# A decoder layer on one core: row sums all on GpSimd, first keys and values moved ahead, ternary clipping on ScalarE

## Chip, core and metric

The kernel runs on one core of a Trainium2 chip. Its time is in device microseconds from the start to the end of one execution. Before the change it took 1395.22 us (median of three runs, 1392.93 to 1395.46).

## The reference

One decoder layer with normalisation behind each part, batch 4, 512 positions, width 512, all in f32:

```python
# self-attention: query is (L=4, N=512, E=512), so the softmax runs over the 4 batch rows, causal
q, k, v = (split_heads(query @ w.T + bias) for each of the three)      # 16 heads of 32
ctx = softmax(where(causal, q @ k.T * scale, -10000)) @ v
x = layernorm(x + ctx @ out_proj.T + out_bias)
# cross-attention to 1024 positions of ctx: 16 query heads, 4 key/value heads
scores = Q @ K.T / sqrt(32) + slope * (key position - query position); masked
x = layernorm(x + (softmax(scores) @ V) @ Wo)
# feed-forward with quantised weights and activations
wq = clip(round(w / mean|w|), -1, 1) * mean|w|                          # ternary
x = layernorm(x + h_bitlinear(silu(bitlinear(x, w_gate)) * bitlinear(x, w_up), w_down))
```

## The kernel before

Three blocks of instructions follow each other, each with its own streams for the five engines, and each starts when all engines are through with the one before: `self_attention`, `cross_attention`, `feed_forward`. Engines wait for each other by semaphores that count finished instructions; each engine works through its stream in order.

**Self-attention** goes over four tiles of 128 positions (`tile`, i = 0 to 3), each with four rows (b = 0 to 3). `row(i, b)` on VectorE adds the bias to the three projected banks (L344), which frees them, then computes scores, probabilities and the context of one row (L356 to L372), with one exponential on ScalarE (L203) in the middle. TensorE's order in a turn is: project row 0, transpose the four contexts of the tile before (L291), project row 1, the four output products of the tile before (L300), project rows 2 and 3. ScalarE copies each transposed context (L212) before the next can be transposed. `norm` on VectorE adds each output (L380), takes statistics and writes x. The two output banks are freed by L380, so TensorE's third output waits for the first add. After the last turn TensorE does `transpose(3)` and `output(3)`.

The three feed-forward weights are made ternary beside this, in 16 chunks of 128x1536 in a ring of four buffers `w_raw`. In tiles 0 and 1 ScalarE sums magnitudes (L226). In tiles 2 and 3, the two turns of a hardware loop, each turn rounds and clips eight chunks in four pairs. `round_weights` on ScalarE does three activations per chunk that add a large number (L234). `clip_weights` on VectorE does two passes per chunk: subtract and minimum (L411), then maximum into bf16 integers (L416). GpSimd issues the store of each chunk (L186) and the load of the next one (L169). ScalarE's stream in a turn is: copies of the transposed contexts of the tile before, pair (0, 1), exponential of row 1, standard deviation (L219), pair (2, 3), exponential of row 2, pair (4, 5), exponential of row 3, pair (6, 7). VectorE's stream is: rows 0 and 1, pair (0, 1), `norm`, pair (2, 3), row 2, pair (4, 5), row 3, pair (6, 7).

**Cross-attention** has 16 groups, four batch elements times four key/value heads (`i`, with `b = i // 4`, `g = i % 4`). A group has 32 slots, one for each pair of a key tile kt (8) and a query head j (4). In a slot TensorE makes one score tile (L897) into one of two banks, and ScalarE takes its exponential (L787) into a ring of six pairs of tiles. Beside that TensorE makes 16 maxima tiles for the next group (L886; in slots 0, 1, 3, 4, 6, 7 and so on), which VectorE reduces (L966), and the products with the values (L910). The rest of TensorE's work is cut into pieces that `cross_period` puts into slots: T (transposes of x), K, V and Q (projections), ext (transposed maxima), den (row sums) and out (output projection). `evict` on ScalarE and `low` on VectorE take the results. Keys and queries are kept as a high and a low part; SyncE copies these parts by DMA into stacked tensors (`stack_keys`, L643 and L645; `stack_queries`, L652, twelve DMAs a group), from which scores and maxima are made.

The row sums of the probabilities: GpSimd adds the tiles of key tiles 0 to 6 (L736, 12 adds of 128x1024 a group), multiplying the context of the group before by the inverse sums in between (L718). Then TensorE sums `acc` over its partitions, four products tiled by columns (L854), in slot 6 of the next group, and adds key tile 7 with four more (L859) in slot 7. GpSimd starts the next group's sums when this is done. In the last group GpSimd sums only up to key tile 4 and TensorE does the rest.

At the start of this block come the jobs in FIRST: four T, two K, two Q, two V, one ext. Of these the second Q and the two V are filled in between the 16 maxima of group 0. SyncE first issues the mask, the constant rows of queries and keys (1 MB and 4 x 128 KB) and `wo` (1 MB), then the store of the converted mask (L634), and waits for the mask's store and the constants before the first `stack_keys`.

**Feed-forward** goes over 16 tiles; the change doesn't touch it.

## Time and profile before

| | before |
|---|---|
| median of three runs | 1395.22 us (1392.93 to 1395.46) |
| profiled execution, its own time | 1396.24 us |
| its span, first to last instruction | 1394.4 us |
| mean granted TensorE clock | 0.948 |
| busy: TensorE | 1200.9 us (86%) |
| busy: VectorE | 859.3 us (62%) |
| busy: ScalarE | 623.5 us (45%) |
| busy: GpSimd | 687.4 us (49%) |
| self-attention ends, cross-attention starts | 319 us |
| cross-attention ends, feed-forward starts | 1024 us |

The profile is of one execution. In its rows PE is TensorE, PEld its weight loads, DVE VectorE, ACT ScalarE, POOL GpSimd and SPq the queue of SyncE; L with a number is a line of the kernel. A timeline row has the start in us from the span's start, the busy time in us, engine, line, instruction, output<-inputs, their shapes, the count (x), and in brackets the idle time before it with what ended it. Names of self-attention tensors begin with a_, of cross-attention with c_, of feed-forward with f_. An f32 product of TensorE is two passes, and each counts.

### The profile page before, as it was taken

Reading aid. Unit: us, or ns where it says so; the run is one execution under the profiler, and the core shown is the slowest. Engines: PE = TensorE matmul, PEld = TensorE weight load, DVE = VectorE, ACT = ScalarE, POOL = GpSimd, SP = SyncE. Lnnn points to the kernel's source line nnn. Section 1 sums busy time; section 2 is a strip of 40 time slices with the busy share of each in tenths; the row PEclk is TensorE's granted clock in tenths of the full one; section 3 lists DMA queues with packets and bytes.
Section 4 is the critical chain, followed back from the end, with each engine's and each line's share of the span. In section 5 each row is a group of like instructions: output and inputs, shape, how many; then the busy total and the mean of one; then the engine's idle time right before and its main releaser. Section 6 shows DMA issues by size and latency. Waiting matters only on the chain. (4 is left out here: it accounts for less than half of the span.)

```text
span 1394.4 us, 15101 instructions
## 1 busy us (share of the span) xinstructions
PE 1200.9 (86%) x5394; PEld 598.8 (43%) x5426; DVE 859.3 (62%) x1075; ACT 623.5 (45%) x1048; POOL 687.4 (49%) x390
## 2 busy tenths in 40 slices
PE   6989797855889999999999999989857888888875
PEld 2434343322534454444544445434214554554553
DVE  0758587872746566665567655655066776776762
ACT  0243223221255545465544655536423555556644
POOL 1010010100168877676787766677615645645652
PEclk9999798977899999999999999999978999999997
DMA  9465152415130111101130010140020000000000
GB/s 333 141 257 186 37 196 99 165 45 122 35 95 24 46 36 47 50 24 47 35 95 24 24 39 20 35 143 2 1 65 0 9 16 16 8 16 16 8 16 23
DMA packets 43736, 90.53 MB, mean 65 GB/s; under 512 B 6328, under 2 KB 22588, under 8 KB 43088
## 3 DMA queue, kind: packets, MB, share of 16 engines
q1 hardware_dynamic: 33904, 53.88, 13.3%
q0 software_dynamic: 6048, 32.25, 6.3%
q10 hardware_dynamic: 3712, 3.48, 0.7%
q8 instruction: 42, 0.69, 0.2%
q14 instruction: 30, 0.25, 0.1%
HBM read 59.15 MB, written 12.47 MB: 51 GB/s over the span
## 5 line engine op out<-in xcount | busy, mean ns | idle before, releaser
L966 DVE TENSOR_REDUCE c_mx<-c_ps_mx 128x1 f32<-128x1024 f32 x256 | 305.3, 1213 | 182.4 <-PE c_ps_mx L886 180.8
L787 ACT ACTIVATE c_probs<-c_ps_s 128x512 f32<-128x512 f32 x512 | 295.2, 599 | 267.8 <-PE c_ps_s L897 255.4
L736 POOL TENSOR_TENSOR c_acc<-c_acc,c_probs 128x1024 f32<-128x1024 f32 x156 | 365.7, 2379 | 9.7 <-ACT c_probs L787 8.9
L897 PE MATMUL c_ps_s<-c_q,c_k 128*128 128x512 f32 x512 | 276.2, 561 | 27.5 <-DMA c_q<-c_top 14.7
L278 PE MATMUL a_ps_qkv<-a_w_qkv,a_xT 128*128 128x512 f32 x384 | 179.1, 628 | 15.2 <-DMA a_xT<-in_xT_t 8.1
L897 PEld LDWEIGHTS c_ps_s<-c_q,c_k 128*128 128x128 f32 x512 | 94.4, 190 | 199.4 <-ACT c_probs L787 127.9
L886 PE MATMUL c_ps_mx<-c_k,c_q 101*128 101x512 f32 x512 | 169.1, 412 | 11.1 <-DMA c_q<-c_q_lo 9.5
L736 POOL TENSOR_TENSOR c_acc<-c_probs 128x1024 f32<-128x1024 f32 x32 | 75.3, 2378 | 207.9 <-PE c_ps_job L859 149.4
L910 PE MATMUL c_ps_pv<-c_probs,c_v 128*32 128x512 f32 x1024 | 138.1, 612 | 0.9 <-ACT c_probs L787 0.9
L278 PEld LDWEIGHTS a_ps_qkv<-a_w_qkv,a_xT 128*128 128x128 f32 x384 | 77.1, 203 | 113.2 <-issue 96.3
L886 PEld LDWEIGHTS c_ps_mx<-c_k,c_q 101*128 101x128 f32 x512 | 97.5, 195 | 49.9 <-issue 17.8
L186 POOL DMA_DIRECT2D w_quantized<-a_w_ints x16 | 9.9, 620 | 152.7 <-DVE a_w_ints L416 151.7
L1307 PE MATMUL f_ps_u<-up_later,f_xqT 128*128 128x512 bf16 x255 | 68.4, 391 | 17.8 <-DVE f_h L1409 17.6
L1409 DVE TENSOR_TENSOR f_h<-f_ps_u,f_act_g 128x512 f32<-128x512 f32 x64 | 44.3, 692 | 63.8 <-PE f_ps_u L1307 37.5
L1299 PE MATMUL f_ps_g<-ctxT,f_xqT 128*128 128x512 bf16 x241 | 65.2, 392 | 13.3 <-ACT f_act_g L1205 10.8
L169 POOL DMA_DIRECT2D a_w_raw<-in_w_ffn x32 | 19.8, 620 | 111.0 <-ACT a_w_raw L226 96.5
L1213 ACT COPY f_hT<-f_ps_job 128x512 f32<-128x512 f32 x64 | 37.4, 587 | 82.6 <-PE f_ps_job L1317 82.6
L1177 POOL TENSOR_TENSOR f_var<-f_moments,f_eps 128x1 f32<-128x1 f32 x16 | 15.5, 966 | 117.6 <-DVE f_moments L1447 117.6
L344 DVE TENSOR_TENSOR a_qkv<-a_ps_qkv,a_b_qkv 128x512 f32<-128x512 f32 x48 | 31.1, 686 | 67.6 <-PE a_ps_qkv L278 37.6
L300 PE MATMUL a_ps_o<-a_w_out,a_cxT 128*128 128x512 f32 x128 | 62.0, 643 | 11.3 <-DVE a_y L380 11.3
L1168 POOL TENSOR_TENSOR f_mix_b<-f_h 128x1024 f32<-128x1024 f32 x16 | 37.5, 2345 | 61.9 <-DVE f_h L1422 61.9
L973 DVE RECIPROCAL c_rden<-c_rden 128x171 f32<-128x171 f32 (+1 forms) x45 | 54.5, 1214 | 19.9 <-ACT c_rden L759 19.9
(161 smaller groups left out, 1736.5 us busy)
## 6 DMA issues: line engine op xcount, KB each, us to landing
a_w_raw<-in_w_ffn POOLq DMA_DIRECT2D x32, 768.0 KB, 6.3
ctxT<-in_ctxT SPq DMA_DIRECT2D x4, 2048.0 KB, 9.1
c_q<-c_q_hi SPq DMA_DIRECT2D x128, 64.0 KB
w_quantized<-a_w_ints POOLq DMA_DIRECT2D x18, 384.0 KB, 2.8
c_k<-c_k_hi SPq DMA_DIRECT2D x32, 128.0 KB
c_q<-c_q_lo SPq DMA_DIRECT2D x64, 64.0 KB
out<-f_res SPq DMA_DIRECT2D x16, 256.0 KB, 2.0
a_w_qkv<-in_w_qkv SPq DMA_DIRECT2D x3, 1024.0 KB, 11.5
```

The costliest lines, as they stand in the source:

```text
L278: last = nc.tensor.matmul(slot(i, n), xT[:, k, b, :], w_qkv[:, k, w * D:(w + 1) * D], start=k == 0, stop=k == KT - 1)
L300: last = nc.tensor.matmul(ps_o[b % 2][:], cxT[:, b, k, :], w_out[:, k, :], start=k == 0, stop=k == KT - 1)
L736: nc.gpsimd.tensor_tensor(to, old, pair_tile(n), ALU.add).then_inc(summed, 1)
L787: nc.scalar.activation(exp_tile(n), ps_s[n % 2][:], ACT.Exp).then_inc(exp_done, 1)
L886: n = nc.tensor.matmul(ps_mx[m % 2][:, c * S:(c + 1) * S], q[0:MX_ROWS, g, j, t * P:(t + 1) * P], k[0:MX_ROWS, g, c * S:(c + 1) * S], star ...
L897: nc.tensor.matmul(ps_s[n % 2][:], k[:, g, kt * P:(kt + 1) * P], q[:, g, j, :], start=True, stop=True).then_inc(s_done, 1)
L910: n = nc.tensor.matmul(ps_pv[DH * j:DH * j + DH, :], v[:, b % 2, kt, DH * g:DH * g + DH], exp_tile(HPG * cell + j), start=kt == 0, stop=kt ...
L966: nc.vector.tensor_reduce(out=mx[:, i % 2, m:m + 1], in_=ps_mx[m % 2][:], axis=AX.X, op=ALU.max).then_inc(mx_taken, 1)
L973: nc.vector.reciprocal(rden[:, cut], rden[:, cut]).then_inc(inverted, 1)
L1299: i = nc.tensor.matmul(ps_g[:], xqT[:, p, k * P:(k + 1) * P], w_gate[:, k, c * D:(c + 1) * D], start=k == 0, stop=k == KT - 1)
L1307: i = nc.tensor.matmul(ps_u[:], xqT[:, p, k * P:(k + 1) * P], w_up[:, k, c * D:(c + 1) * D], start=k == 0, stop=k == KT - 1)
L1409: nc.vector.tensor_tensor(h[:, p, c * D:(c + 1) * D], ps_u[:], act_g[:, c % 2, :], ALU.mult).then_inc(h_ready, 1)
```

## The change

It has three parts.

1. **Row sums.** GpSimd adds key tile 7 as well (14 adds a group). The den job has one piece, the four products of L854, in slot 7; only the last group still sums tiles 5 to 7 on TensorE. ScalarE's wait for a free ring pair is on the add for every key tile.
2. **First keys and values.** K and V of batch element 0 are computed by TensorE in the self-attention, after the last projection and ahead of `transpose(3)`, in the four projection banks. ScalarE and VectorE take them there. The parts of keys, values and queries share their memory with the ring `w_raw`, so ScalarE first waits until all chunks are clipped. Of the twelve first query DMAs the four of the low part are issued by ScalarE.
3. **Ternary weights.** ScalarE clips from below with a Relu over the whole chunk, `relu(w + 1 - MAGIC)`; VectorE's one pass is minimum with 2 and subtract 1, into bf16.

```diff
-def self_attention(nc, A, x_sb, ahead, staged, w_mean, w_quantized, up_later):
+def self_attention(nc, A, x_sb, ahead, staged, w_mean, w_quantized, up_later, parts_later):
...
-        w_raw = sb("w_raw", [P, W_RING, 3, W_CHUNK])
+        w_raw = parts_later[:].rearrange("p r (m c) -> p r m c", m=3)
+        k_hi, k_lo, v = keys_values(parts_later)
...
+        unmagic = sb("unmagic", [P, 1])
...
+            nc.gpsimd.memset(unmagic[:], 1.0 - MAGIC).then_inc(small_set, 1)
...
-                pool.wait_ge(small_set, 4 + r)
+                pool.wait_ge(small_set, 5 + r)
...
-
-            act.wait_ge(small_set, 3)
+                    act.wait_ge(w_biased, 3 * (W_PER_TURN * (i - 2) + n) + 3)
+                    nc.scalar.activation(w, w, ACT.Relu, bias=unmagic[:, 0:1]).then_inc(w_clipped, 1)
+
+            act.wait_ge(small_set, 4)
...
+            act.wait_ge(w_done, W_CHUNKS)
+            for c in range(2):
+                act.wait_ge(kv_done, c + 1)
+                nc.scalar.activation(k_hi[:, c * S:(c + 1) * S], ps_qkv[c][:], ACT.Copy).then_inc(keys_high, 1)
+            for c in range(2):
+                act.wait_ge(kv_done, c + 3)
+                nc.scalar.copy(v[:, 0, 4 * c:4 * c + 4, :], ps_qkv[2 + c][:].rearrange("p (k c) -> p k c", k=4)).then_inc(kv_split, 1)
...
+            act.wait_ge(kv_split, 4)
...
+
+            def first_keys_values():
+                pe.wait_ge(ahead_in, 16 * 6)
+                pe.wait_ge(qkv_taken, 3 * B * NT)
+                for c in range(2):
+                    for n in range(KT):
+                        last = nc.tensor.matmul(ps_qkv[c][:], ahead["wk"][:, n, :], ahead["ctxT"][:, n, c * S:(c + 1) * S],
+                                                start=n == 0, stop=n == KT - 1)
+                    last.then_inc(kv_done, 1)
+                for c in range(2):
+                    for t in range(4):
+                        for n in range(KT):
+                            last = nc.tensor.matmul(ps_qkv[2 + c][:, t * P:(t + 1) * P],
+                                                    ahead["ctxT"][:, n, (4 * c + t) * P:(4 * c + t + 1) * P], ahead["wv"][:, n, :],
+                                                    start=n == 0, stop=n == KT - 1)
+                    last.then_inc(kv_done, 1)
...
+            first_keys_values()
...
-                    dve.wait_ge(w_biased, 3 * c + 3)
-                    nc.vector.tensor_scalar(w, w, MAGIC, 1.0, ALU.subtract, ALU.min).then_inc(w_clipped, 1)
-
...
-                    nc.vector.tensor_scalar(ints, w, -1.0, None, ALU.max).then_inc(w_done, 1)
+                    nc.vector.tensor_scalar(ints, w, 2.0, 1.0, ALU.min, ALU.subtract).then_inc(w_done, 1)
...
+            for c in range(2):
+                dve.wait_ge(keys_high, c + 1)
+                nc.vector.scalar_tensor_tensor(out=k_lo[:, c * S:(c + 1) * S], in0=ps_qkv[c][:], scalar=1.0,
+                                               in1=k_hi[:, c * S:(c + 1) * S].bitcast(F32), op0=ALU.mult,
+                                               op1=ALU.subtract).then_inc(kv_split, 1)
...
-PIECES = {"T": 1, "K": 4, "Q": 4, "V": 4, "ext": 1, "den": 2, "out": 4}
+PIECES = {"T": 1, "K": 4, "Q": 4, "V": 4, "ext": 1, "den": 1, "out": 4}
...
-FIRST = [("T", 0, t) for t in range(NT)] + [("K", 0, c) for c in range(2)] + [("Q", 0), ("Q", 1)] \
-    + [("V", 0, c) for c in range(2)] + [("ext", 0)]
+FIRST = [("T", 0, t) for t in range(NT)] + [("Q", 0), ("Q", 1)] + [("ext", 0)]
...
-        put(("den", i - 1), 6, 7)
+        put(("den", i - 1), 7)
...
-def cross_attention(nc, A, x_sb, ahead, staged, up_later, w_quantized, w_ffn_in):
+def keys_values(parts):
+    flat = parts[:].rearrange("p r c -> p (r c)")
+    k_hi, k_lo = (flat[:, n * S2:(n + 1) * S2].bitcast(F32R) for n in range(2))
+    return k_hi, k_lo, flat[:, 2 * S2:4 * S2].rearrange("p (n t c) -> p n t c", n=2, t=KVT)
+
+
+def query_parts(parts):
+    flat = parts[:].rearrange("p r c -> p (r c)")
+    return (flat[:, 4 * S2 + n * S2:4 * S2 + (n + 1) * S2].rearrange("p (n s) -> p n s", n=2).bitcast(F32R) for n in range(2))
+
+
+def cross_attention(nc, A, x_sb, ahead, staged, up_later, parts_later, w_quantized, w_ffn_in):
...
+        k_hi, k_lo, v = keys_values(parts_later)
+        q_hi, q_lo = query_parts(parts_later)
...
-        ADDS = 2 * (KVT - 2)
+        ADDS = 2 * (KVT - 1)
...
-                finished(sp, ("K", b, 1))
+                if b:
+                    finished(sp, ("K", b, 1))
...
-                for r, part in enumerate((q_hi, q_hi, q_lo)):
+                for r, part in enumerate((q_hi, q_hi, q_lo)[:3 if i else 2]):
...
-                    sp.wait_ge(job_done, JOB["V", b, 1] + 1)
+                    if b:
+                        sp.wait_ge(job_done, JOB["V", b, 1] + 1)
...
-                for kt in range(1, KVT - 1 if i < GROUPS - 1 else LAST_SUMMED):
+                for kt in range(1, KVT if i < GROUPS - 1 else LAST_SUMMED):
...
-                    if kt == KVT - 1:
-                        act.wait_ge(job_done, JOB["den", of] + 1)
-                    else:
-                        act.wait_ge(summed, ADDS * of + 2 * (max(kt, 1) - 1) + p + 1)
+                    act.wait_ge(summed, ADDS * of + 2 * (max(kt, 1) - 1) + p + 1)
...
+                if job == ("Q", 0):
+                    finished(act, job)
+                    for j in range(HPG):
+                        act.dma_start(q[2 * DH:3 * DH, 0, j, :].bitcast(F32),
+                                      q_lo[DH * j:DH * j + DH, 0, :].bitcast(F32)).then_inc(stack_in[0], 16)
...
-                    if piece == 0:
-                        pe.wait_ge(summed, ADDS * (of + 1) if of < GROUPS - 1 else ADDS * of + 2 * (LAST_SUMMED - 1))
+                    alone = range(KVT if of < GROUPS - 1 else LAST_SUMMED, KVT)
+                    pe.wait_ge(summed, ADDS * (of + 1) if of < GROUPS - 1 else ADDS * of + 2 * (LAST_SUMMED - 1))
+                    for j in range(HPG):
+                        i = nc.tensor.matmul(to[DH * j:DH * j + DH, :], ones[:], acc[:, j, :], start=True, stop=not alone)
+                    if alone:
+                        pe.wait_ge(exp_done, SLOTS * (of + 1))
+                    for kt in alone:
...
-                            i = nc.tensor.matmul(to[DH * j:DH * j + DH, :], ones[:], acc[:, j, :], start=True, stop=False)
-                    else:
-                        pe.wait_ge(exp_done, SLOTS * (of + 1))
-                        for kt in range(KVT - 1 if of < GROUPS - 1 else LAST_SUMMED, KVT):
-                            for j in range(HPG):
-                                i = nc.tensor.matmul(to[DH * j:DH * j + DH, :], ones[:], exp_tile(SLOTS * of + HPG * kt + j),
-                                                     start=False, stop=kt == KVT - 1)
+                            i = nc.tensor.matmul(to[DH * j:DH * j + DH, :], ones[:], exp_tile(SLOTS * of + HPG * kt + j),
+                                                 start=False, stop=kt == KVT - 1)
...
-                        finished(pe, FIRST[9])
-                    finished(pe, ("V", b, 1))
+                        finished(pe, FIRST[5])
+                    if b:
+                        finished(pe, ("V", b, 1))
...
-            for job in FIRST[:7]:
+            for job in FIRST[:5]:
...
-            fill = [(job, piece) for job in FIRST[7:10] for piece in range(PIECES[job[0]])]
+            fill = [(job, piece) for job in FIRST[5:6] for piece in range(PIECES[job[0]])]
...
-            for job in FIRST[4:7]:
-                low(job)
+            low(("Q", 0))
...
+            parts_later = until_cross.enter_context(nc.sbuf_tensor("parts_later", [P, W_RING, 3 * W_CHUNK], F32))
...
-            self_attention(nc, A, x_sb, ahead, staged, w_mean, w_quantized, up_later)
-            cross_attention(nc, A, x_sb, ahead, staged, up_later, w_quantized, w_ffn_in)
+            self_attention(nc, A, x_sb, ahead, staged, w_mean, w_quantized, up_later, parts_later)
+            cross_attention(nc, A, x_sb, ahead, staged, up_later, parts_later, w_quantized, w_ffn_in)
...
```

## Rows read from the trace of the kernel before

**Rows 1.** Windows of the cross-attention: us, then busy us (instructions) per engine, clock, DMA.

```profile
600.00:700.00 100.00, 97.39 (x489) 47.55 (x488) 57.34 (x55) 56.86 (x104) 67.46 (x35) 1.00 0.14 34
```

**Rows 2.** Timeline of VectorE, first turn of the loop: start, us, instruction.

```profile
166.21 0.96 DVE L411 TENSOR_SCALAR a_w_raw<-a_w_raw 128x1536 f32<-128x1536 f32 x1 [0.15 <-DVE up_later L372]
...
169.94 0.68 DVE L380 TENSOR_TENSOR a_y<-a_ps_o,a_xn 128x512 f32<-128x512 f32 x1
...
190.26 1.88 DVE L344 TENSOR_TENSOR a_qkv<-a_ps_qkv,a_b_qkv 128x512 f32<-128x512 f32 x3
...
204.88 1.88 DVE L344 TENSOR_TENSOR a_qkv<-a_ps_qkv,a_b_qkv 128x512 f32<-128x512 f32 x3
```

**Rows 3.** Groups by form, ScalarE: busy us, mean ns, idle before.

```profile
L1230 ACT ACTIVATE f_y_under<-f_y_rounded,f_top 128x1024 bf16<-128x1024 f32 x32 | 36.4, 1145 | 0.0
```

**Rows 4.** Timeline of ScalarE in the same turn of the loop.

```profile
183.24 2.21 ACT L234 ACTIVATE a_w_raw<-a_w_raw,a_magic,a_w_rmean 128x512 f32<-128x512 f32 x3
...
196.39 4.32 ACT L234 ACTIVATE a_w_raw<-a_w_raw,a_magic,a_w_rmean 128x512 f32<-128x512 f32 x6
...
212.16 4.32 ACT L234 ACTIVATE a_w_raw<-a_w_raw,a_magic,a_w_rmean 128x512 f32<-128x512 f32 x6
```

**Rows 5.** Window of the self-attention's end.

```profile
282.00:292.00 10.00, 0.00 (x0) 0.00 (x0) 9.44 (x9) 4.87 (x8) 0.00 (x0) 0.50 0.05 20
```

**Rows 6.** Timeline of the self-attention's end, all engines.

```profile
280.01 1.88 DVE L344 TENSOR_TENSOR a_qkv<-a_ps_qkv,a_b_qkv 128x512 f32<-128x512 f32 x3
...
291.52 0.56 ACT L212 COPY a_cxT<-a_ps_t 128x512 f32<-128x512 f32 x1
...
296.81 15.98 PE L300 MATMUL a_ps_o<-a_w_out,a_cxT 128*128 128x512 f32 x32
...
312.90 0.69 DVE L380 TENSOR_TENSOR a_y<-a_ps_o,a_xn 128x512 f32<-128x512 f32 x1 [1.29 <-PE a_ps_o L300]
```

**Rows 7.** Timeline of the cross-attention's start: one job of keys, one piece of values.

```profile
327.81 3.60 PE L839 MATMUL c_ps_pv<-ctxT,wk 128*128 128x512 f32 x8
...
351.19 1.09 PEld L843 LDWEIGHTS c_ps_job<-wv,ctxT 128*128 128x128 f32 x8
```

**Rows 8.** Timeline of the same stretch: SyncE's DMA issues and the first maximum.

```profile
322.95 0.40 SPq L634 DMA_DIRECT2D mask_rows<-c_acc  x1
...
332.86 0.56 SPq L643 DMA_DIRECT2D c_k<-c_k_hi  x1
...
336.22 4.94 SPq L652 DMA_DIRECT2D c_q<-c_q_hi  x8
...
345.19 1.22 PE L886 MATMUL c_ps_mx<-c_k,c_q 101*128 101x512 f32 x2 [9.49 <-DMA c_q<-c_q_lo]
```

**Rows 9.** Windows of one microsecond; the last two columns are DMA share and GB/s.

```profile
331.00:332.00 1.00, 1.00 (x3) 0.38 (x3) 0.00 (x0) 0.56 (x1) 0.00 (x0) 1.00 0.81 295
332.00:333.00 1.00, 1.00 (x4) 0.42 (x3) 0.69 (x1) 0.04 (x1) 0.00 (x0) 1.00 0.05 18
```

**Rows 10.** Timeline of TensorE's scores in slots 4 to 7 of group 3.

```profile
531.22 0.50 PE L897 MATMUL c_ps_s<-c_q,c_k 128*128 128x512 f32 x1
...
532.19 0.50 PE L897 MATMUL c_ps_s<-c_q,c_k 128*128 128x512 f32 x1
...
533.62 0.50 PE L897 MATMUL c_ps_s<-c_q,c_k 128*128 128x512 f32 x1
...
535.52 0.50 PE L897 MATMUL c_ps_s<-c_q,c_k 128*128 128x512 f32 x1
```

**Rows 11.** GpSimd's adds: ns min/median/max of the line, then the timeline.

```profile
L736 POOL TENSOR_TENSOR c_acc<-c_acc,c_probs x156: 2348/2377/2427, 383.2 to 998.7; 128x1024 f32<-128x1024 f32 x156
...
537.66 4.70 POOL L736 TENSOR_TENSOR c_acc<-c_probs 128x1024 f32<-128x1024 f32 x2 [10.11 <-PE c_ps_job L859]
...
949.08 4.74 POOL L736 TENSOR_TENSOR c_acc<-c_probs 128x1024 f32<-128x1024 f32 x2 [15.07 <-PE c_ps_job L859]
...
981.19 4.70 POOL L736 TENSOR_TENSOR c_acc<-c_probs 128x1024 f32<-128x1024 f32 x2 [2.82 <-PE c_ps_job L859]
```

8 lines of the change are left out of this document (3 added, 5 removed).

## The prediction

> **What bounds the kernel now.** The kernel has three blocks in a row, so I read the busy time by stretches first, then each block by its own limit. In the cross-attention TensorE is busy 97.4 of 100 us at full clock and GpSimd 67.5 [rows 1]: work taken from TensorE there should shorten the block, and GpSimd has room. The timeline of the self-attention shows a relay instead: VectorE computes a row, ScalarE rounds and copies, TensorE projects, and each waits in turn; what counts there is who comes late for whom. The feed-forward block is not touched, and its data are loaded long before it starts: it costs nothing. Times below are places in the old trace, and "later" is against them.
>
> **Ternary weights.** The change removes one VectorE pass per chunk (16 in all) and adds one Relu of 128x1536 on ScalarE. On VectorE a pair of chunks took from 166.21 to 169.94, 3.73 us for four passes [rows 2]; two passes save 1.9. The Relu has no row at this size. The nearest is the Relu with a bias column over 1024 columns, 1.145 us [rows 3]; with the 512-column rounding at 0.72 each (4.32 for six [rows 4]) that makes a slope of 0.425 per 512 and 1.57 for 1536. I take 1.6, with ends 1.14 (the extra columns free) and 2.2 (as slow as three passes of 512). The wait for the third rounding adds some 0.05, so a pair on ScalarE goes from 4.32 to 7.6 us.
> The loop has two turns with four pairs each:
> - Pair 1 is rounded long before VectorE comes. It saves 1.9, and that counts: the first add of the normalisation behind it (169.94 [rows 2]) frees the bank that TensorE's third output waits for.
> - Pair 2 is rounded only after the deviation, from 183.24 [rows 4]. ScalarE ends at 190.85, VectorE's last pass at 191.8, where its next row started at 190.26 [rows 2]: 1.5 later. A wait takes the place of the pass.
> - Pair 3: 196.39 + 7.6 + 0.97 = 205.0 [rows 4] against 204.88 [rows 2]: 0.1 later.
> - Pair 4 starts at 212.16 [rows 4]. Queued behind it on ScalarE are the copies of the transposed context, which TensorE's transposes and then the next projection wait for. In the first turn they come 3.3 later. In the second, see below.
> Sum: 2 x (-1.9 + 1.5 + 0.1) + 3.3 = **2.7 later**. GpSimd's chunk loads and stores follow VectorE's pass as before and are far ahead of their use; the extra memset is at the start, where nothing waits.
>
> **First keys and values, end of the self-attention.** They are covered by the time in which TensorE stood still, at the lower of its clock levels (0.00 busy, clock 0.50, from 282 to 292 [rows 5]). The job can start when the last row has left its banks, at 281.9 [rows 6]. Keys are two jobs of eight passes, 3.5 us each; values are eight pieces of 1.09 [rows 7]: 15.7 us. With the clock just fallen, some 5 us run at half speed and cost 2.6: done at 300.2. But the cover ends at 291.52, where ScalarE began to copy the last transposes [rows 6]. Now those transposes stand behind the values on TensorE, and the copies behind two key copies (which wait for the last clipping, 296.3) and two value copies on ScalarE. First copy: 300.9. From there to the last output's add it took 291.52 to 312.90, 21.4 us [rows 6], half of it at the low level. With TensorE warm from the values the outputs take 4 x 3.5 = 14.0 instead of 15.98, and I estimate 1.6 less for the transposes: 17.8, so the end is 318.7, **5.8 later**. The keys' low parts on VectorE (two of 0.7) fall where it idled for the outputs. Bounds: 3 (the clock doesn't fall), 8 (it stays low for 9 us).
>
> **Start of the cross-attention.** The keys' 7 us leave TensorE's queue ahead of the first query, whose low part is ready at 329.3 instead of 336.2 (where its DMAs began [rows 8]). But SyncE waits for the mask's store before the first key stack. That store was issued at 322.95 [rows 8], behind 2.5 MB in the same queue, and the DMA engines were 81% busy in the microsecond to 332 and 5% in the next [rows 9]. So I place its landing at 332.4: the key stack starts only 0.4 before its old 332.86 [rows 8]. Its four DMAs take 2.3 us, eight query DMAs 4.9 (4.94 [rows 8]): 339.7. The last four (2.5 us by the same rate) are issued by ScalarE from 329.3, beside them; behind them waits only the second query's eviction, which TensorE's work ends later anyway. With the old 1.5 us to landing the first maximum runs at 341.2 instead of 345.19 [rows 8]: **4.0 earlier**. If the mask lands near 330 it is 6.5; if the two queues crowd each other, 2. The values' pieces leave the stretch of the first 16 maxima, but VectorE's 1.24 us each sets the pace there: nothing. SyncE's later stacks and the context load wait for jobs of the first group as before.
>
> **Row sums.** In each group TensorE loses one piece of four column-tiled products and GpSimd gains two adds. A slot with a score, a maximum and such a piece took from 533.62 to 535.52, 1.90 us; one without it 531.22 to 532.19, 0.97 [rows 10]. That is 0.93 per group, and in 14 groups **13.0 less** (bounds 0, all lost to the pace of the exponentials, and 13.9, all 15 sums). The two adds are 4.75 us at 2.377 [rows 11]. GpSimd had been idle 10.11 us before its first add, waiting for the sum [rows 11]; take off 1.3 for the sum itself and 0.93 for the earlier slot, and 7.9 are left for 4.75: 3.1 spare. ScalarE's ring waits now on the add in place of the sum, which is earlier.
> The last but one group is the exception. It has no projections left, so it is short (949.08 to 981.19), and GpSimd is idle for only 2.82 us at its end, all of it TensorE's sum [rows 11]. Now the sum waits for the two adds: 981.19 - 2.82 + 4.75 + 1.35 = 984.5, **3.3 later**. In the last group TensorE's output pieces wait for GpSimd's product, so this stays lost. Bounds 2.4 and 4.7.
>
> **Sum.** 2.7 + 5.8 - 4.0 - 13.0 + 3.3 = -5.2 us. The profiled execution took 1396.24 us (span 1394.4), so 1391.0; the median of the runs shown is 1.0 below it: **1390.0 us**.
>
> **A rule that speaks against it.** The adds onto the sum lie between 2.348 and 2.427 us, all 156 of them [rows 11], beside a VectorE busy for over half the time [rows 1]: none was held up by as much as 0.1 us. The Trainium skill ("SBUF — State Buffer", who interferes with whom) says that VectorE and GpSimd share a port pair under an exclusive lock, held for a whole instruction. By that rule 30 more adds are 30 more occasions to block, and the time would be that of rival 2. The trace bears out little of it here.
>
> **Rivals.**
> 1. *Slower: the freed slot is not given back.* Place: slot 6 of each group. Scores have two banks and wait for ScalarE's exponentials, so a shorter slot may only lengthen that wait. The other terms cost 7.8 us together, so the 14 groups must return 0.56 us each; below that the change loses. At 0.2 it is 5.0 slower: 1400 us. For it: the slots before show waits for exponentials. Against: TensorE idles 2.6% in all [rows 1], and slots of 0.97 exist. Chance 0.14.
> 2. *GpSimd becomes the bound of every group.* The spare 3.1 us over 14 adds is 0.22 each: from 2.60 us an add, GpSimd sets the period. At 2.73 each group is 1.8 longer, 25 us on top of the forecast: 1415 us. Against: the spread above. Chance 0.04.
> 3. *The relay runs warm.* With VectorE 1.9 earlier in pair 1, TensorE's pause before its third output shrinks, and its clock might not fall there (2 us in each turn), nor before the keys (2.6): 1383 us. Against: the long pauses stay. Chance 0.20.
> 4. *The self-attention costs more.* With the Relu at 2.2, pairs 2 and 3 cost 1.2 more in both turns and pair 4 once, 6 us; or the tail is 8 and the start gives 2, 4 us. About 5: 1395 us, no change. Chance 0.17.
> The forecast has 0.45, with 1385 to 1394 as its own range.
>
> **The numbers.** A difference below 0.2% (2.8 us) can't be told from none in this kernel. Faster: 0.35 of the forecast and all of rival 3, 0.55. Same: 0.10 of the forecast, 0.13 of rival 4, 0.03 of rival 1, 0.26. Slower: 0.19. For 8 in 10 the range takes in rival 3 and most of rivals 1 and 4: 1381 to 1400.
>
> **What would show it.** Right: group periods 0.9 us shorter; GpSimd's idle before its first add down from 10 us to about 4.5; the last but one group's sum waiting for GpSimd; VectorE waiting for ScalarE's Relu in pair 2; TensorE at the values until about 300; the first key stack still issued some 13 us after the block begins, and the first maximum 4 us sooner after it. Wrong: periods as before, adds of over 2.5 us, a key stack by 330, or a self-attention that ends no later than it did.

## The result, and the profile after

The changed kernel took 1383.14 us (median of seven runs, 1380.99 to 1388.47); before took 1392.93 beside it. The ratio is 0.9934, 95% interval 0.9922 to 0.9947: 9 us faster, where 5 were forecast. The rival "the relay runs warm" named 1383, but from a kernel before at 1395.22: it was 12 us faster than that, against 9.

The profiled execution took 1383.01 us, its span is 1381.2 us (before 1394.4). 1.7 of the 13.2 us between the spans lie ahead of the first chunk that is clipped, where only one small memset is new: VectorE takes the weights' mean at 138.08, before at 139.78. I therefore cut each trace at landmarks and count from that mean:

- **loop**: to the last output's add of the second turn (the last L413 there; L380 before);
- **tail**: to the last output's add of the self-attention;
- **start**: to VectorE's first maximum of the cross-attention;
- **groups**: to GpSimd's first add of the last group;
- what remains is the last group and the feed-forward.

This table is worked out from timeline rows of all the kernels; the experiments in its lower lines come further down (us):

```
                          mean at   loop    tail   start   groups   rest    span
before                    139.78   115.23   57.89   33.55   634.74  413.2   1394.4
after                     138.08   112.49   63.69   30.98   622.91  413.1   1381.2
row sums alone            139.05   113.71   57.82   33.51   624.38  413.2   1381.7
clipping alone            138.10   112.50   62.46   33.54   635.03  412.9   1394.5
keys/values alone         138.60   113.84   64.92   29.75   633.10  414.5   1394.7
after, mask store moved   139.22   115.11   63.10   27.48   623.20  412.4   1380.5
after, group 14 exempt    139.43   115.10   63.09   30.75   618.99  413.1   1380.5
after, keys early         139.13   115.24   61.89   31.26   622.97  413.3   1383.8
after, mixed clipping     139.25   107.00   65.22   30.31   623.62  413.5   1378.9
all four edits            138.82   106.97   57.54   27.63   619.12  414.3   1364.4
after, once more          138.53   112.55   63.70   31.17   623.36  412.5   1381.8
four, but two-pass clip   139.61   115.19   57.43   27.10   617.86  413.5   1370.7
```

The loop of one and the same code varies from profile to profile, 113.7 to 115.2 with the two passes of before and 112.5 to 115.2 with the Relus in all pairs, so a single pair of profiles is not to be read closer than 2.7 us there. The profiles are of two kinds, which can be told apart just behind the mean, where ScalarE copies the transposed contexts. First before, then after:

```profile
140.66 0.58 ACT L212 COPY a_cxT<-a_ps_t 128x512 f32<-128x512 f32 x1 [7.78 <-DVE a_w_rmean L438]
142.51 0.59 ACT L212 COPY a_cxT<-a_ps_t 128x512 f32<-128x512 f32 x1 [1.27 <-PE a_ps_t L291]
```

```profile
138.96 0.58 ACT L218 COPY a_cxT<-a_ps_t 128x512 f32<-128x512 f32 x1 [7.78 <-DVE a_w_rmean L468]
140.36 0.58 ACT L218 COPY a_cxT<-a_ps_t 128x512 f32<-128x512 f32 x1 [0.81 <-PE a_ps_t L307]
```

The second copy starts 1.85 us behind the first in before, the two-pass clipping and the three kernels with the mask store moved, group 14 exempt or keys early; it is 1.40 in the other seven. Like with like, the Relus in all pairs made the loop 115.1 to 115.2 for 115.2 in the first kind, and 112.5 for 113.7 to 113.8 in the second. Before and after are of different kinds, so about 1.5 of the 2.7 us between them is not the change's.

Against before the changed kernel is 2.7 shorter in the loop, 5.8 longer in the tail, 2.6 shorter at the start and 11.8 shorter in the groups.

**Groups.** The same windows as [rows 1], scores as [rows 10] and adds as [rows 11], of after:

```profile
600.00:700.00 100.00, 97.59 (x482) 49.79 (x483) 62.21 (x57) 57.49 (x104) 85.84 (x42) 1.00 0.13 29
```

```profile
529.94 0.50 PE L943 MATMUL c_ps_s<-c_q,c_k 128*128 128x512 f32 x1
530.75 0.40 PE L943 MATMUL c_ps_s<-c_q,c_k 128*128 128x512 f32 x1
532.54 0.74 PE L943 MATMUL c_ps_s<-c_q,c_k 128*128 128x512 f32 x2
```

```profile
L780 POOL TENSOR_TENSOR c_acc<-c_acc,c_probs x186: 2336/2378/2415, 382.7 to 985.6; 128x1024 f32<-128x1024 f32 x186
```

```profile
532.79 4.70 POOL L780 TENSOR_TENSOR c_acc<-c_probs 128x1024 f32<-128x1024 f32 x2 [4.22 <-PE c_ps_job L900]
...
932.36 4.73 POOL L780 TENSOR_TENSOR c_acc<-c_probs 128x1024 f32<-128x1024 f32 x2 [8.33 <-PE c_ps_job L900]
...
968.15 4.69 POOL L780 TENSOR_TENSOR c_acc<-c_probs 128x1024 f32<-128x1024 f32 x2 [1.94 <-PE c_ps_job L900]
```

The slot that lost its piece fell from 1.90 us [rows 10] to 0.81 (529.94 to 530.75). TensorE is as busy as before, 97.6 of 100, with the work of a shorter period. GpSimd is now at 85.8, and its idle time ahead of a sum is 4.22 where it was 10.11 [rows 11]: it still sets nothing. The last-but-one group runs from 932.36 to 968.15, 35.79 us for 32.11 before.

**Loop and tail.** VectorE in the first turn, answering to [rows 2]; then TensorE's output products in that turn, and the new Relu:

```profile
165.33 0.68 DVE L413 TENSOR_TENSOR a_y<-a_ps_o,a_xn 128x512 f32<-128x512 f32 x1
...
180.71 0.96 DVE L446 TENSOR_SCALAR a_w_ints<-parts_later 128x1536 bf16<-128x1536 f32 x1 [0.70 <-ACT parts_later L243]
184.43 0.96 DVE L446 TENSOR_SCALAR a_w_ints<-parts_later 128x1536 bf16<-128x1536 f32 x1 [2.76 <-ACT parts_later L243]
185.30 1.88 DVE L377 TENSOR_TENSOR a_qkv<-a_ps_qkv,a_b_qkv 128x512 f32<-128x512 f32 x3
```

```profile
166.16 7.11 PE L316 MATMUL a_ps_o<-a_w_out,a_cxT 128*128 128x512 f32 x16 [3.17 <-DVE a_y L413]
```

```profile
L243 ACT ACTIVATE parts_later<-parts_later,a_unmagic x16: 1574/1575/1577, 146.8 to 290.2; 128x1536 f32<-128x1536 f32 x16
```

The Relu takes 1.575 us. In pair 2 VectorE waits for it, 0.70 and 2.76 us, as forecast. What wasn't in the sum is TensorE: its pause ahead of the third output is 3.17 us where it was 5.06, and the sixteen passes behind it took 7.11 us where they took 9.05.

The tail, answering to [rows 6]:

```profile
278.99 9.62 PE L325 MATMUL a_ps_qkv<-ctxT,wk 128*128 128x512 f32 x16 [7.86 <-DVE a_qkv L377]
...
288.44 7.31 PE L331 MATMUL a_ps_qkv<-wv,ctxT 128*128 128x128 f32 x64
...
291.56 1.83 DVE L446 TENSOR_SCALAR a_w_ints<-parts_later 128x1536 bf16<-128x1536 f32 x2 [0.23 <-DVE up_later L405]
293.42 1.08 ACT L274 ACTIVATE parts_later<-a_ps_qkv 128x512 fp32r<-128x512 f32 x2 [1.64 <-DVE a_w_ints L446]
...
296.27 0.59 ACT L218 COPY a_cxT<-a_ps_t 128x512 f32<-128x512 f32 x1
...
300.25 13.90 PE L316 MATMUL a_ps_o<-a_w_out,a_cxT 128*128 128x512 f32 x32
...
314.26 0.69 DVE L413 TENSOR_TENSOR a_y<-a_ps_o,a_xn 128x512 f32<-128x512 f32 x1 [1.29 <-PE a_ps_o L316]
```

TensorE starts the keys when the last row's banks are free, 28.4 us behind the loop's end (26.9 before: pair 2's lateness, in full), and is through with the values 16.8 us later; only then come the transposes and their copies. The outputs run at the full clock, 13.90 us for 15.98.

**Start.** SyncE's issues and the first maximum, answering to [rows 8]:

```profile
321.18 0.35 SPq L670 DMA_DIRECT2D c_mask<-in_mask  x1
...
324.67 0.40 SPq L676 DMA_DIRECT2D mask_rows<-c_acc  x1
...
335.26 1.83 SPq L686 DMA_DIRECT2D c_k<-parts_later  x3
...
337.61 4.94 SPq L695 DMA_DIRECT2D c_q<-parts_later  x8
...
343.99 1.22 PE L932 MATMUL c_ps_mx<-c_k,c_q 101*128 101x512 f32 x2 [13.50 <-DMA c_q<-parts_later]
```

The first key stack comes 10.6 us after the mask's store was issued; before it was 9.9. TensorE stands still for 13.5 us and waits for DMAs.

### The profile page after: what moved, and what is told of

Same layout as the page of the kernel before. It is cut to its first block and busy times, and to the rows that moved or that the text cites. A ratio compares the mean times of both kernels' runs of the same rounds, so it can differ in the third digit from the quotient of the medians.

```text
span 1381.2 us, 14925 instructions
## 1 busy us (share of the span) xinstructions
PE 1185.0 (86%) x5274; PEld 596.1 (43%) x5306; DVE 842.4 (61%) x1059; ACT 648.6 (47%) x1064; POOL 754.0 (55%) x421
## 3 DMA queue, kind: packets, MB, share of 16 engines
q1 hardware_dynamic: 33712, 53.61, 13.5%
## 5 line engine op out<-in xcount | busy, mean ns | idle before, releaser
L780 POOL TENSOR_TENSOR c_acc<-c_acc,c_probs 128x1024 f32<-128x1024 f32 x186 | 435.7, 2380 | 9.5 <-ACT c_probs L828 8.8
L932 PE MATMUL c_ps_mx<-c_k,c_q 101*128 101x512 f32 x512 | 173.5, 422 | 16.7 <-DMA c_q<-parts_later 13.5
L957 PE MATMUL c_ps_pv<-c_probs,parts_later 128*32 128x512 f32 x1024 | 138.5, 613 | 0.9 <-ACT c_probs L828 0.9
L294 PEld LDWEIGHTS a_ps_qkv<-a_w_qkv,a_xT 128*128 128x128 f32 x384 | 76.4, 201 | 112.5 <-issue 94.1
L1223 POOL TENSOR_TENSOR f_var<-f_moments,f_eps 128x1 f32<-128x1 f32 x16 | 15.5, 967 | 117.5 <-DVE f_moments L1493 117.5
L1345 PE MATMUL f_ps_g<-ctxT,f_xqT 128*128 128x512 bf16 x241 | 65.2, 392 | 13.7 <-ACT f_act_g L1251 11.2
L175 POOL DMA_DIRECT2D parts_later<-in_w_ffn x32 | 17.0, 531 | 109.3 <-ACT parts_later L232 94.6
L1376 PE MATMUL f_ps_y<-f_had,f_hT 128*128 128x128 f32 x512 | 65.9, 277 | 0.2 <-ACT f_hT L1259 0.2
```

The source lines that it names most:

```text
L294: last = nc.tensor.matmul(slot(i, n), xT[:, k, b, :], w_qkv[:, k, w * D:(w + 1) * D], start=k == 0, stop=k == KT - 1)
L780: nc.gpsimd.tensor_tensor(to, old, pair_tile(n), ALU.add).then_inc(summed, 1)
L932: n = nc.tensor.matmul(ps_mx[m % 2][:, c * S:(c + 1) * S], q[0:MX_ROWS, g, j, t * P:(t + 1) * P], k[0:MX_ROWS, g, c * S:(c + 1) * S], star ...
L957: n = nc.tensor.matmul(ps_pv[DH * j:DH * j + DH, :], v[:, b % 2, kt, DH * g:DH * g + DH], exp_tile(HPG * cell + j), start=kt == 0, stop=kt ...
L1345: i = nc.tensor.matmul(ps_g[:], xqT[:, p, k * P:(k + 1) * P], w_gate[:, k, c * D:(c + 1) * D], start=k == 0, stop=k == KT - 1)
L1376: i = nc.tensor.matmul(ps_y[:, m * P:(m + 1) * P], hT[:, m * P:(m + 1) * P], had[:], start=True, stop=True)
```

## The experiments

Ratios are to the kernel before, run on the same chip.

### One part at a time

**Row sums alone.** Before, with part 1 of the change:

```diff
-        ADDS = 2 * (KVT - 2)
+        ADDS = 2 * (KVT - 1)
...
-        put(("den", i - 1), 6, 7)
+        put(("den", i - 1), 7)
```

> The kernel before with the row sums alone changed (GpSimd adds all eight key tiles' probabilities, except in the last group); weights, keys and values as before. Theory: the whole gain of the change lies here. Fourteen group boundaries each give back about one slot: in the pair of profiles the periods from the first group to the last but one fell by 15.7 us, and the last-but-one group then grew by 3.7, since its last add on GpSimd waits for the last tile where TensorE used to sum it: net -12, a time of about 1381 against 1393, 0.9914 of before. The freed slot is seen as a step of 0.8 us where before had 1.9. Rival: part of that gain came from the queues of loads that the moved keys and values shifted; then this kernel alone gives clearly less than -12. Rival from the prediction's sum: 0.93 per group less 3.3, -9.7.

Measured 1383.58 us, ratio 0.9920 (0.9907 to 0.9933): -11.2. In the profile the groups lost 10.4: the 14 freed slots gave 14.4 and the last-but-one group cost 4.0. Most of the gain of the whole change lies here. But the interval, -13.0 to -9.3 us, takes in both the first theory's -12 and the -9.7 of the prediction's sum, and the rival that some of the gain came with the keys and values isn't excluded: the whole change shortened the groups by 11.8, and the keys and values alone (below) by 1.6. Most of that 1.6 is in the group before the last but one, whose period is 44.3 to 47.2 us over the twelve profiles, so it can't be told from its spread.

**Clipping alone.** Before, with part 3:

```diff
+                    act.wait_ge(w_biased, 3 * (W_PER_TURN * (i - 2) + n) + 3)
+                    nc.scalar.activation(w, w, ACT.Relu, bias=unmagic[:, 0:1]).then_inc(w_clipped, 1)
...
-                    nc.vector.tensor_scalar(w, w, MAGIC, 1.0, ALU.subtract, ALU.min).then_inc(w_clipped, 1)
```

> The kernel before with the ternary weights alone changed (Relu on ScalarE, one clipping pass on VectorE). The prediction's sum gave the change +2.7: pair 1 -1.9, pair 2 +1.5, pair 3 +0.1 in each of two turns, and +3.3 once for pair 4. The profile after the change shows one thing more in the first turn: TensorE's pause ahead of its third output was 3.17 us where it had been 5.06, its granted clock did not fall, and the output took 1.7 us less. Theory now: the loop comes out 1.3 us shorter, and pair 4's last Relus push back the first copies of the tail's row by what is left, so the whole is between -1.5 and +1.5 us (0.999 to 1.001 of before). Rival (the prediction's sum): +2.7, 1.002. Rival: ScalarE, where the Relus stand, delays more in the tail, where keys and values are not moved here: over +4.

Measured 1397.03 us, ratio 1.0021 (1.0011 to 1.0031): +2.9. My newer theory falls: the loop did gain, but the tail is 4.6 longer. The row's banks are free 1.4 later behind the loop's end, which is pair 2, and the row's first transposed copy another 3.2 later, which is pair 4. The figure of the prediction, +2.7, is met, but by luck. It counted pair 4's 3.3 in one turn only, since keys and values cover it in the second; here nothing does, so its own terms make +6.0, and the shorter pause in the loop gave back what was missing.

**First keys and values alone.** Before, with part 2.

> The kernel before with the first keys and values alone moved into the self-attention's end. Prediction's sum: tail +5.8, start of the cross-attention -4.0, together +1.8. From the pair of profiles: tail +4.4 to +4.7, start -2.9, together +1.5 to +1.8, 1.001 of before. The mask store on SP's queue, not the keys and values, is what the first key stack waits for, so that little comes back. Rival: the move pays for itself, because without the Relus ahead of it ScalarE's copies of the tail come earlier: the tail costs 1 to 2 us and the whole is -1 to -2. Rival: something in the cross-attention's first group, where the keys and values no longer stand, gives more: under -3.

Measured 1395.77 us, ratio 1.0007 (0.9998 to 1.0016): +1.0. The tail is 7.0 longer, the start 3.8 shorter and the groups 1.6. The rival that the Relus' absence lets the copies come earlier falls: the row's first copy comes 45.2 us behind the loop's end, where the changed kernels with keys and values in the same place have 45.1 to 45.7. The timeline of its tail:

```profile
288.97 7.31 PE L327 MATMUL a_ps_qkv<-wv,ctxT 128*128 128x128 f32 x64
...
295.71 1.09 ACT L270 ACTIVATE parts_later<-a_ps_qkv 128x512 fp32r<-128x512 f32 x2 [6.68 <-DVE a_w_ints L445]
...
297.63 0.63 ACT L216 COPY a_cxT<-a_ps_t 128x512 f32<-128x512 f32 x1
```

The row's first copy stands behind the last clipping, the end of the values and ScalarE's four copies of keys and values; in the kernel before it stood at 291.52 [rows 6], 36.5 us behind the loop's end.

The product of the three ratios is 0.9948, 2 us above the whole change's 0.9934, which is inside the intervals. The tails say more: 4.6 and 7.0 alone, 5.8 together. The row's first copy is 4.6 and 8.7 later alone (41.1 and 45.2 us behind the loop's end for 36.5) and 9.2 together: while pair 4's Relus hold ScalarE, TensorE is at the keys and values anyway. Another part is the clock: the outputs took 15.60 us with the keys and values alone and 13.90 in the changed kernel.

### What each cost hangs on

**Mask store.** The changed kernel with two DMAs moved:

```diff
-            sp.dma_start(wo[:], A["wo"].rearrange("(k p) n -> p k n", p=P)).then_inc(wo_in, 16)
-            sp.wait_ge(mask_ready, 1)
-            sp.dma_start(mask_rows, acc[0:B, 0:2, :].rearrange("b c s -> b (c s)")).then_inc(mask_stored, 16)
...
             stack_queries(1)
+            sp.dma_start(wo[:], A["wo"].rearrange("(k p) n -> p k n", p=P)).then_inc(wo_in, 16)
...
+                if job == ("T", 0, NT - 1):
+                    act.wait_ge(mask_ready, 1)
+                    act.dma_start(mask_rows, acc[0:B, 0:2, :].rearrange("b c s -> b (c s)")).then_inc(mask_stored, 16)
```

> The changed kernel, with the store of the mask issued from ScalarE's queue, behind its evictions, instead of from SP's, and the load of the output weights moved behind the second key stack. Against the changed kernel. Theory: the first key stack at 335.26 waits for the mask store to land, which was issued some 10 us earlier and lies behind the bulk loads issued just ahead of it; with them out of the way the store lands in 2 to 3 us, the key stack comes 3 to 5 us earlier in relation to the block's start, the first maximum about 3.5 earlier, and the whole is -3 to -4 us. Rival: the keys, or the query stack's own transfer, are as late as the mask, and the first maximum moves by less than 1 us. Rival: the load of the output weights comes late for something, or the issue on ScalarE delays its evictions: slower than the changed kernel.

Measured 1381.63 us, ratio 0.9901 (0.9887 to 0.9915), for 0.9934 of the changed kernel. Its timeline:

```profile
324.36 0.35 SPq L670 DMA_DIRECT2D c_mask<-in_mask  x1
...
328.10 0.53 ACTq L842 DMA_DIRECT2D mask_rows<-c_acc  x1
...
334.75 1.94 SPq L683 DMA_DIRECT2D c_k<-parts_later  x3
```

The key stack comes 10.4 us after SyncE's first issue of the block where it was 14.1, and the start is 3.5 us shorter: the first theory holds. By the ratios the whole is 4.6 us shorter, give or take 2.6. What was late is the 1 MB of output weights and the store behind it in one queue: in after these weights landed at 335.24, and the key stack started at 335.26. SyncE's waits name what it waited for, first of after, then of this kernel:

```profile
SPq L686 <- DMA mask_rows<-c_acc: 3.6, 1, 3.6
```

```profile
SPq L675 <- DMA c_k<-staged_k_ext: 6.8, 1, 6.8
```

The gate is now the last constant row of the keys: the key stack starts within 0.1 us of its landing in all three kernels with the store moved. The Trainium skill ("DMA: Bandwidth & Descriptors", on queues, rings and completion order) says that a DMA engine takes turns between the queues that have work for it; the trace fits that. It doesn't tell the store's own queue from the weights' absence: I moved both at once.

**Last-but-one group.** The changed kernel, with group 14 leaving key tile 7 to TensorE:

```diff
+        UNTIL = [KVT] * (GROUPS - 2) + [KVT - 1, LAST_SUMMED]
...
-                    alone = range(KVT if of < GROUPS - 1 else LAST_SUMMED, KVT)
+                    alone = range(UNTIL[of], KVT)
```

> The changed kernel, but the last-but-one group, like the last, leaves its last key tile's probabilities to TensorE to sum. Against the changed kernel. Theory: in that group GpSimd's last add stands on the path (the group's period grew from 32.11 to 35.79 us between the profiles, by 3.68), since the tail behind it has less work to cover it; with the tile given back the group is 3.3 to 3.7 us shorter, minus the slot that returns (about 1): the whole -2.5 to -3.7 us. Rival: the growth comes from the order of the slots in the last groups, not from the late add, and nothing changes (within 1 us).

Measured 1380.51 us, ratio 0.9890 (0.9876 to 0.9904). The group is back at 31.73 us:

```profile
935.63 4.74 POOL L781 TENSOR_TENSOR c_acc<-c_probs 128x1024 f32<-128x1024 f32 x2 [8.30 <-PE c_ps_job L904]
...
967.36 4.71 POOL L781 TENSOR_TENSOR c_acc<-c_probs 128x1024 f32<-128x1024 f32 x2 [2.44 <-PE c_ps_job L909]
```

The theory holds: the groups are 3.9 us shorter than in after. The ratios put it at 6 us, give or take 3.

**Keys and values early.** The changed kernel, with TensorE's keys behind the projection of the last row, in a bank that is free by then and in the widened bank of the weights' mean; and with ScalarE's copies of the context ahead of those of keys and values:

```diff
+                for c in range(2):
+                    if c == 0:
+                        pe.wait_ge(qkv_taken, 3 * B * NT - 3)
+                    else:
+                        pe.wait_ge(w_mean_ready, 1)
...
+            transposed(NT - 1)
             act.wait_ge(w_done, W_CHUNKS)
```

> The changed kernel, with the first keys computed right behind the projection of the last row and the values behind the transposes' outputs, so that they fill TensorE's waits in the tail instead of standing between them; ScalarE's copy of the row's transposed tile stays ahead of the copies of keys and values. Against the changed kernel. Theory: the 17 us of keys and values cost 4.4 us at the tail because they start late; started at the projection's end they fit in the wait for the normalisation, and 4 to 5 us come back. Rival: the copies of keys and values on ScalarE and VectorE delay the row's own chain (normalisation, evictions) by as much as TensorE gains: less than 1.5 us either way. Rival: they delay it by more: slower.

The values are where the edit puts them, behind the keys and ahead of the last transposes, and not behind the outputs as the expectation has it.

Measured 1385.70 us, ratio 0.9925 (0.9908 to 0.9942). The theory fails; the first rival's figure holds, for another reason. The tail is 61.9, still 4 above before: in the profile TensorE is through with the values at 290, but ScalarE's Relus of pair 4 keep the first copy back to 295.50. That is 41.1 us behind the loop's end, 4.0 to 4.6 earlier than without the edit, but most of it is lost again: TensorE stood still before the row's transposes, and the outputs took 15.36 us for the 13.90 of after:

```profile
300.79 15.36 PE L316 MATMUL a_ps_o<-a_w_out,a_cxT 128*128 128x512 f32 x32
```

**Mixed clipping.** The changed kernel, with pairs 1 and 3 by Relu, pairs 2 and 4 by the two VectorE passes of before.

> The changed kernel, with pairs 1 and 3 of the weights clipped by Relu on ScalarE and pairs 2 and 4 by the two VectorE passes of the kernel before. Against the changed kernel. Theory: the Relus paid in pair 1 (-2.9 us to its first add) and cost in pair 2 (+1.6 in each turn, two waits for ScalarE of 0.70 and 2.76 us) and in pair 4 (+3.2 once, the last row's transposed copy); with these two back on VectorE, which is idle there, the whole is -5 to -6 us. Rival: VectorE's extra pass of pair 2 comes ahead of the adds and gives back what the wait took: within 1.5 us.

Measured 1382.02 us, ratio 0.9910 (0.9896 to 0.9925): 2 to 3 us, half of what I expected and not clear of noise. The loop gained 5.5 to 8.1 and is the shortest so far, but the tail is the longest, 65.2. Without the last Relus the row's first copy comes no earlier, 45.5 us behind the loop's end, since keys and values and the last clipping still stand before it; and the outputs took 15.51 us, at a granted clock of 0.90 on the average:

```profile
295.85 15.51 PE L318 MATMUL a_ps_o<-a_w_out,a_cxT 128*128 128x512 f32 x32
```

**All four edits.**

> The changed kernel with the four edits together: mask store on ScalarE's queue, the last-but-one group's last tile left to TensorE, keys and values started early in the tail, pairs 2 and 4 clipped on VectorE. Against the changed kernel. Theory: the four lie in different stretches (the loop, the tail, the start of the cross-attention, its end), so that their gains add: -14 to -17 us, a time of about 1367. Rival: mixed pairs and early keys both give back the same wait of the tail (pair 4's and the keys' share), and then 3 us are counted twice: -11 to -13. Rival: each is hidden by the next wait: above -6.

Measured 1367.57 us, ratio 0.9805 (0.9792 to 0.9817): 27 us under the kernel before, 17 to 18 under the changed one. The tail, in the timeline:

```profile
269.62 3.60 PE L330 MATMUL a_ps_w<-ctxT,wk 128*128 128x512 f32 x8
...
273.06 7.31 PE L337 MATMUL a_ps_qkv<-wv,ctxT 128*128 128x128 f32 x64
...
278.20 4.32 ACT L241 ACTIVATE parts_later<-parts_later,a_magic,a_w_rmean 128x512 f32<-128x512 f32 x6
280.20 0.60 PE L309 MATMUL a_ps_t<-ident,up_later 128*128 128x128 f32 x4
282.43 0.56 ACT L219 COPY a_cxT<-a_ps_t 128x512 f32<-128x512 f32 x1
...
303.33 0.69 DVE L419 TENSOR_TENSOR a_y<-a_ps_o,a_xn 128x512 f32<-128x512 f32 x1 [1.29 <-PE a_ps_o L318]
```

The values end at 280.4, ahead of the transposes that need the row, and the copy follows pair 4's 4.32 us without a Relu. The tail is 57.5, that of before: keys and values are free here. All four combinations of the two causes are there: tails of 63.1 to 63.7 with neither edit, 61.9 with early keys alone, 65.2 with mixed pairs alone, 57.5 with both. The row's first copy, counted from the loop's end, shows why: 45.1 to 45.7, 41.1, 45.5 and 36.6. It comes at the later of two delays. The keys and values are the later one, so without the Relus alone nothing moves; without the keys and values alone the Relus remain. So the two add more together than apart, against my rival that they would be counted twice.

### Loose ends

**The changed kernel once more, unaltered.**

> The changed kernel once more, unaltered, to see whether its loop runs in one way only. Theory: the same instructions of the loop run in two ways. In the profile of the changed kernel and in that of the clipping alone, TensorE kept its full clock in the first turn and 76.5 us lay between the mean of the weights and the turn's last transposed copy; in three further kernels whose loop is the same to the letter the clock fell there and the same stretch took 80.3. So this profile shows one of the two lengths, 76.5 or 80.3, and its time falls within the spread of the first measurement, 1381 to 1388, with a ratio of 0.9934 give or take 0.0015. Rival: the length goes with the rest of the kernel (the code behind the loop, another chip), and this one shows 76.5 again; a ratio clearly outside 0.992 to 0.995 would say that kernels of different calls can't be compared by their ratios at all.

Measured 1383.58 us, ratio 0.9927 (0.9913 to 0.9940). The stretch is 76.6 us again, so the test doesn't tell theory from rival. (It ends at the first of ScalarE's next copies of the context, not the last as the expectation has it.) What the clock does is in the windows of the first turn, first of after and then of the kernel with the mask store moved, whose loop is the same:

```profile
160.00:170.00 10.00, 6.83 (x16) 2.78 (x16) 9.11 (x14) 1.36 (x2) 2.27 (x4) 1.00 0.36 98
170.00:180.00 10.00, 10.00 (x25) 4.40 (x24) 7.29 (x17) 3.32 (x5) 0.00 (x0) 1.00 0.80 296
```

```profile
160.00:170.00 10.00, 6.82 (x14) 2.74 (x13) 9.02 (x15) 1.51 (x2) 2.27 (x4) 0.86 0.22 49
170.00:180.00 10.00, 10.00 (x20) 4.35 (x19) 5.54 (x9) 0.00 (x0) 0.00 (x0) 0.80 0.51 193
```

The same pause of 3.17 us left the clock at full speed, 1.00, in one and went with a stretch at the lower of its two levels in the other. In the second turn it is the other way round, and there after's outputs behind the pause take 8.80 us for the 7.11 of its first turn:

```profile
241.73 8.80 PE L316 MATMUL a_ps_o<-a_w_out,a_cxT 128*128 128x512 f32 x16 [3.16 <-DVE a_y L413]
```

In the kernel with the mask store moved the outputs of the first turn took longer still:

```profile
168.24 9.95 PE L316 MATMUL a_ps_o<-a_w_out,a_cxT 128*128 128x512 f32 x16 [3.18 <-DVE a_y L413]
```

After, its repeat and the clipping alone all lost the clock in the second turn; the three kernels with the mask store moved, group 14 exempt or keys early all in the first; the two with mixed pairs in neither. This goes with the two kinds of profile: behind the 3.17 us pause of the first turn the clock fell in all three of the kind with the copies 1.85 us apart, and in none of the five of the other kind. So the outcome went with something that was there before the turn began; what sets the kind isn't shown.

**All four edits, but two-pass clipping everywhere.**

> The kernel of all four edits, but every weight chunk clipped by the two VectorE passes of the kernel before, none by Relu: what the third part of the change is worth where nothing else of the tail stands in its way. Theory: the Relus are worth having in pairs 1 and 3, because the shorter work of VectorE there shortens TensorE's wait for the evictions (3.2 us where it was 5.1), which also keeps its clock up: the loop of the mixed version took 72.1 us to the first transposed copy where the two passes took 75.2 to 76.6, and the second turn 34.9 to its fourth add where they took 38.5. So this kernel is 6 to 7 us slower than the one of all four edits (0.9805 of before): about 0.985. Rival: the mixed version's gain is a matter of clock luck in that one profile, and the two are equal within 2 us (0.979 to 0.982).

Measured 1372.51 us, ratio 0.9837 (0.9822 to 0.9853): 4.5 us slower than with the mixed pairs, give or take 3, and 6.3 by the spans. The intervals don't touch. This kernel ran on another chip than the one of all four edits, each with the kernel before beside it. The loop is 115.2 for 107.0, about 1.5 of it the kind of profile (the two-pass loops of the other kind took 113.7 and 113.8), and TensorE waits again as before ahead of the third output:

```profile
170.58 5.61 PE L312 MATMUL a_ps_o<-a_w_out,a_cxT 128*128 128x512 f32 x8 [5.06 <-DVE a_y L413]
```

So the Relus of pairs 1 and 3 together are worth having. That those of pairs 2 and 4 are not is told by the loops (107.0 with the mixed pairs, 112.5 to 115.2 with all Relus) and the tail; one pair by itself was never tested.

## Why the prediction was right, and where not

The sign of the whole held, and so did most of the mechanism; 9 us were measured for 5. Term by term, between the two profiles:

- **Row sums, -13.0 and +3.3: right, mis-sized.** The last-but-one group cost 3.7 (35.79 less 32.11), and the exemption gave it back. The freed slots gave 15.5: 14.4 over the 13 periods (places 421.21 to 949.08 before, 418.90 to 932.36 after) and 1.1 in the first group. The step that missed is "that is 0.93 per group": I priced the slot without the piece by another slot, 0.97, and it became 0.81; the period fell by 1.11. With the row sums alone the slots gave 14.4 and the group cost 4.0, so about 1 us of the 15.5 is open. GpSimd's adds kept their time, 2336 to 2415 ns with 30 more of them. By the lock that the Trainium skill ("SBUF — State Buffer", who interferes with whom) describes, the 30 are 30 more occasions to be held up; no row shows one. The page has this only for some of VectorE's instructions, which the prediction left out.
- **Ternary weights, +2.7: the Relu priced rightly, the pause left out.** The Relu took 1.575 us for 1.6, and pair 2's waits came. But the step "pair 1 saves 1.9" left out what a shorter pause does to TensorE, although it stood among the rivals: the pause became 3.17 us, and the clock stayed up behind it in one of the two turns. The sum had the loop 1.1 longer to this landmark (one turn of all four pairs, +3.0, and pair 1 again, -1.9); it was 2.7 shorter between the two profiles, and 0 to 1.3 shorter between profiles of one kind. So the term missed in the loop by 1 to 2.4 even then, and 1.5 of its error is the choice of profile. That the clipping alone came to +2.9 is luck, as said above.
- **Keys and values, +5.8: right.** For the tail the sum had pairs 2 and 3, 1.6, and this: 7.4 against 5.8 measured. Keys started 1.5 later, as summed; the keys took 9.5 us for 9.6; the values' pieces were priced at 1.09 us and took 0.91 (7.31 for eight), 1.4 in all, which is nearly the whole difference. From the row's first copy to the last add it took 18.0 us for the 17.8 of the sum.
- **Start, -4.0: too hopeful by 1.4.** The gate was named rightly, the mask's store behind the bulk loads, and the experiment confirms it. But "I place its landing at 332.4" took it to be as late as before, and the key stack came 1.0 later behind the last add: 0.7 between the store's issue and the stack, 0.3 before. ScalarE's four query DMAs beside it aren't the cause: with the clipping alone, where there are none, the stack also came 0.95 later, and with the keys and values alone, where they are, 0.2 earlier, and that part gave 3.8. What in the clipping delays it stays open.

The errors were -2.5, -3.8, -1.6 and +1.4, with +0.4 for the last-but-one group, in the terms' order. They and the 1.7 us ahead of the mean explain the spans, 13.2 us apart; the runs are 9 us apart, so part of these errors belongs to the two profiles and not to the kernels. The rival that fits best is the third, at half strength: one turn kept its clock, and before the keys it fell, where their 16 passes took 9.62 us and two jobs of 3.60 [rows 7] make 7.2. The first (the slot not given back) is refuted, and so is the second (GpSimd as the bound): adds at 2.38, far from the 2.60 that it needed.

## What to carry to other kernels

Costs in a relay don't add: of two delays that end at the same wait the later one counts, so undoing one of them shows little (the tail moved by about -1.5 and +1.8 us here) and undoing both a lot (-6). A saving also need not arrive whole, since an engine that stood still before its work may then do it at a lower clock (outputs of 15.4 and 15.5 us for 13.9). Before you price a part that fills a pause, ask what else ends at that pause, and test the pair. Move work from one engine to another item by item: in the pairs where the old engine was the late one the move paid, in the others it was itself the wait. And a few bytes that gate a block shouldn't stand in a queue behind a megabyte that nobody needs yet.

## What the runs showed of the hardware

In the twelve profiles TensorE's pause ahead of the third output was 5.06 us in eight turns (before, row sums alone, keys and values alone, two-pass clipping), and the granted clock fell to its lower level during it or just behind it in all eight. It was 3.17 us in the other sixteen, and there it fell in six, never in both turns of a kernel. At full clock the sixteen passes behind the pause took 7.10 us. Where the clock fell they took 8.75 to 9.05 behind the long pauses; behind the short ones they took 8.80 in the second turn (three times) and 9.95 in the first (three times). So a fall cost 1.7 to 2.9 us. The kind of the profile, seen in the copies just behind the weights' mean, went with the first turn's outcome in all eight profiles with the short pause; what sets it stays open.
